# Product-key attention: one-hot key lookup by subtract and minimum of absolutes in place of compare, multiply and sum

## What was changed

A small new operation writes `coded[s, r] = r + topi[s, r] / 256` (32 elements) in the search. In place of the compare and the multiply, one pass over 512 elements subtracts the winner's rank from every coded value, and the reduction takes the minimum of the absolute values in place of the sum. What is left is the key over 256, so the last operation multiplies by 256 where it only added the head's offset.

```diff
+    CODE = 256.0
+        coded = sb("coded", [P, PS, TOP])
...
                 mix(7)
+                need(i2)
+                v.scalar_tensor_tensor(coded[:, :, :], topi[:, :, :], 1.0 / CODE,
+                                       iota16[:, :].unsqueeze(1).to_broadcast([P, PS, TOP]),
+                                       ALU.mult, ALU.add)
...
-                hot1 = step(v.tensor_tensor(hot[:, :, :, :], finr[:, :, :].unsqueeze(3).to_broadcast(both),
-                                            iota16[:, :].unsqueeze(1).unsqueeze(1).to_broadcast(both),
-                                            ALU.is_equal))
+                near = step(v.tensor_tensor(hot[:, :, :, :],
+                                            coded[:, :, :].unsqueeze(2).to_broadcast(both),
+                                            finr[:, :, :].unsqueeze(3).to_broadcast(both), ALU.subtract))
                 mix(12)
-                need(hot1)
-                need(i2)
-
-                hot2 = step(v.tensor_tensor(hot[:, :, :, :], hot[:, :, :, :],
-                                            topi[:, :, :].unsqueeze(2).to_broadcast(both), ALU.mult))
                 mix(13)
-                need(hot2)
+                need(near)
                 keys = step(v.tensor_reduce(part[:, :, :].rearrange("p s k -> p (s k)"),
-                                            hot[:, :, :, :].rearrange("p s k r -> p (s k) r"), AX.X, ALU.add))
+                                            hot[:, :, :, :].rearrange("p s k r -> p (s k) r"), AX.X, ALU.min,
+                                            apply_absolute_value=True))
...
-                v.tensor_scalar(rowi[:, q, :], rowf[:, :], hoff[:, bass.ds(h, 1)], None, ALU.add)\
+                v.tensor_scalar(rowi[:, q, :], rowf[:, :], CODE, hoff[:, bass.ds(h, 1)], ALU.mult, ALU.add)\
                     .then_inc(rows_ready, 1)
```

## The program it belongs to

```python
scores, idx = jax.lax.top_k(sim, PK_TOPK)              # two lists of 16 of 128 keys
idx0 = idx[0]
idx1 = idx[1] * NUM_KEYS
index = (idx0[..., :, None] + idx1[..., None, :]).reshape(b, n, HEADS, PK_TOPK * PK_TOPK)
score = (scores[0][..., :, None] + scores[1][..., None, :]).reshape(b, n, HEADS, PK_TOPK * PK_TOPK)
final_scores, pk_idx = jax.lax.top_k(score, FINAL_TOPK)
final_indices = jnp.take_along_axis(index, pk_idx, axis=-1)   # ranks of the winners -> table rows
final_scores = jax.nn.softmax(final_scores, axis=-1)
...
ind = indices + offsets[None, None, :, None]
k = jnp.einsum('bnhk,bnhkd->bnhd', kv_scores, keys_table[ind])
v = jnp.einsum('bnhk,bnhkd->bnhd', kv_scores, values_table[ind])
...                                                    # causal attention over all rows, times Wo
```

## Baseline

| | kernel before |
|---|---|
| median of 3 runs | 4807.15 us |
| span of the profiled execution | 4809.8 us |
| busy: DVE (VectorE) / POOL (GpSimd) | 3483.8 us (72%) / 3365.7 us (70%) |
| busy: PE (TensorE) / ACT (ScalarE) | 2831.4 us (59%) / 1772.3 us (37%) |
| first gather / last gather starts | 382.5 us / 4761.9 us |
| one gather on POOL, min / median / max | 942 / 946 / 2826 ns |
| POOL's wait for the row numbers (`rowi`, L871) | 401.0 us in 60 waits, the first of them 380.3 us |

### One profiled run, no edit

The page is one execution under the profiler, slowest core; times in us unless marked ns, Lnnn a source line. Parts: engine busy times, 40 slices in busy tenths (PEclk is TensorE's granted clock), DMA queues, the critical chain, the costliest instruction groups (busy, mean ns, idle before and its releaser), DMA issues.

```text
span 4809.8 us, 54888 instructions
## 1 busy us (share of the span) xinstructions
PE 2831.4 (59%) x14056; PEld 2118.1 (44%) x14056; DVE 3483.8 (72%) x12219; ACT 1772.3 (37%) x3962; POOL 3365.7 (70%) x3341
## 2 busy tenths in 40 slices
PE   5883456734666456744666356744567356754567
PEld 4772245523454334533455234533445234533445
DVE  5887677866777677766777667776777677776774
ACT  3552234522344234522344234522344123432344
POOL 0006777777777777777777777777777777777774
PEclk9996578966788578966788678966789568876789
DMA  4642333333333333333333333333333333333332
GB/s 118 156 128 75 101 102 99 102 101 99 101 101 102 101 99 100 101 100 100 101 100 102 102 100 100 101 101 99 100 100 101 101 100 100 101 102 104 105 102 68
DMA packets 172647, 489.83 MB, mean 102 GB/s; under 512 B 54797, under 2 KB 61579, under 8 KB 169003
## 3 DMA queue, kind: packets, MB, share of 16 engines
q0 software_dynamic: 159744, 436.42, 31.0%
q1 hardware_dynamic: 12586, 49.92, 4.0%
HBM read 484.42 MB, written 1.70 MB: 101 GB/s over the span
## 4 chain that ended last, share of the span: by engine, by line
POOL 65%; issue 22%; PE 6%; DVE 4%; DMA 1%; ACT 1%; POOLq 0%; SPq 0%; DVEq 0%; ACTq 0%
POOL gath L297 65%; PE psO L376 2%; PE psQ L376 2%; PE psT L363 1%; DMA gath<-in_kv_table,rowi 1%; DVE kvm L919 1%; ACT prT L491 1%; PE psO L440 0%; DVE hot L859 0%; DVE rneg L941 0%; DVE part L863 0%; PE psS L457 0%; PE psS L338 0%; DVE rowi L871 0%; DVE hn L695 0%
## 5 line engine op out<-in xcount | busy, mean ns | idle before, releaser
L297 POOL DMA_INDIRECT gath<-in_kv_table,rowi x3328 | 3364.1, 1011 | 1396.5 <-issue 995.5
L919 DVE SCALAR_TENSOR_TENSOR kvm<-gath,wmix,kvm 128x256 f32<-128x256 f32 x3120 | 1488.7, 477 | 773.0 <-DMA gath<-in_kv_table,rowi 763.5
L440 PE MATMUL psO<-val,prT 128*128 128x128 f32 x5616 | 1016.9, 342 | 1220.5 <-ACT prT L491 1220.3
L440 PEld LDWEIGHTS psO<-val,prT 128*128 128x128 f32 x5616 | 924.7, 250 | 1290.8 <-ACT prT L491 1290.4
L457 PE MATMUL psS<-keyT,qT 128*128 128x512 f32 (+3 forms) x1568 | 835.9, 684 | 117.7 <-ACT keyT L491 117.7
L491 ACT ACTIVATE prT<-psT 128x512 f32<-128x512 f32 (+3 forms) x966 | 502.5, 547 | 595.2 <-PE psT L423 477.3
L491 ACT ACTIVATE srow<-psS 128x512 f32<-128x512 f32 (+3 forms) x784 | 427.3, 552 | 545.8 <-PE psS L457 459.0
L457 PEld LDWEIGHTS psS<-keyT,qT 128*128 128x128 f32 x1568 | 306.2, 224 | 564.8 <-issue 265.0
L423 PE MATMUL psT<-ident,prow 128*128 128x128 f32 x2808 | 484.5, 308 | 0.0
L570 ACT ACTIVATE fexp<-fin,fneg 128x16 f32<-128x16 f32 x208 | 63.9, 307 | 1021.0 <-DVE fneg L832 1020.8
L941 DVE TENSOR_REDUCE rneg<-srow 128x1 f32<-128x128 f32 (+12 forms) x208 | 404.2, 1943 | 12.7 <-ACT srow L491 12.7
(11 more groups left out here) (125 smaller groups left out, 3701.3 us busy)
## 6 DMA issues: line engine op xcount, KB each, us to landing
gath<-in_kv_table,rowi POOLq DMA_INDIRECT x3328, 2.7
gath<-in_adj SPq DMA_DIRECT2D x26, 1455.6 KB, 8.3
gath<-in_adj SPq DMA_DIRECT2D x25, 207.9 KB, 9.1
out_x<-xs SPq DMA_DIRECT2D x25, 64.0 KB
wpk<-in_wqpkT SPq DMA_DIRECT2D x1, 512.0 KB, 5.7
kpk<-in_keysT SPq DMA_DIRECT2D x1, 512.0 KB, 7.3
Wqs<-in_Wq SPq DMA_DIRECT2D x1, 512.0 KB, 19.5
Wos<-in_Wo SPq DMA_DIRECT2D x1, 512.0 KB, 20.7
```

The lines of the kernel that those rows point to most:

```text
L297: pool.indirect_dma_start(gath[:, q, k, :], None, kv_table, bass.IndirectOffsetOnAxis(ap=rowi[:, q, k:k + 1], axis=0))\
L440: one = mm(psO[:, 0:D], prT[:, g % 2, b * P:(b + 1) * P], val[:, j, :], start=(j == 0), stop=(j == t % NT))
L919: one = v.scalar_tensor_tensor(dst, gath[:, q, k, :], wmix[:, q, k:k + 1], dst, ALU.mult, ALU.add)
```

## Expected

The prediction took GpSimd's gathers, stretched by VectorE operations, as the bound. One pass less was worth about 22 us, the new operation gave back 1 to 2, so 4807 - 20 = 4787 us, range 4758 to 4811.

## Timing with the edit

New time over old: 0.9933, so faster.

The changed kernel takes 4771.76 us (median of 4 runs, 4768.77 to 4778.19) against 4805.53 us for the kernel before in the same series (4803.89 to 4807.65): a ratio of 0.9933, 95% interval 0.9919 to 0.9947, or 34 us less.

What follows compares the result with a forecast made beforehand.

Steps and rivals of the forecast that it cites:

- the side: Whole kernel: faster by over 0.2%, chance 0.60; within 0.2%, 0.28; slower by over 0.2%, 0.12.
- the cause: GpSimd's gathers: one of two VectorE passes of 0.68 us that stretch them is taken away, about 22 us.
- the sum: Whole kernel: about 22 us gained, 1 to 2 us given back, so 4807 - 20 = 4787 us.
- GpSimd as the bound, and VectorE's shortening worth nothing in itself: Chain that ended last: gathers and their gaps make 87%; VectorE's own shortening only adds idle time there.
- Two-input operations hold a gather, reductions don't: VectorE beside gathers: operations with two tensor inputs seem to hold a gather until they end (1.50 against 0.95 us), reductions not.
- One pass met at a random moment, 0.11 us a step, 22 us: The removed 0.68 us pass: 0.19 us a step at random, scaled to 0.11; over 208 steps about 22 us.
- The new small operation gives back 1 to 2 us: The new 32-element operation: estimated at 0.17 us like the one at L867, gives back 1 to 2 us.
- The additions fall at other moments: Gathers starting just behind additions: 0.16 us more a step, 33 us, giving 4820 us; slower by over 0.2% had 0.12.
- the way to the slow side: Additions shifted by the missing pass: 33 us more, giving 4820 us; slower by over 0.2% had chance 0.12.

## Review

### Why the prediction was right on the side and the cause, and too small in the sum

**The main cause of the 34 us.** GpSimd's gathers set the end, and VectorE's operations with two inputs in SBUF hold them off. The change lowered the gathers' total stretch over their usual 946 ns from 215.8 to 177.5 us; their waits didn't change. It came in three parts, which can be read from kernels that undid one at a time. (SBUF and PSUM are the two on-chip memories; matmuls write to PSUM. Addition k is the weighted addition of piece k of the 16 gathered pieces, counted from 0; the coding operation is the new small one that writes `coded`.)

- A pass like the multiply put back into the changed kernel, with both inputs in SBUF, gave 4819.05 us, 11.7 us above the 4807.31 us of the kernel before measured beside it. With its small input in PSUM, of the same length and at the same place, it gave 4799.84 us. So the pass's own hold was worth 19 us.
- That second kernel is 7.5 us below the kernel before, the changed kernel 33.8 us below the one measured beside it. The 26 us between are those that the pass cost by pushing additions 13 and 15 into the way of the next gathers: their stretch is 36.8 us with the pass and 8.2 without. A pass of nearly the same length put ahead of the subtract cost nothing (4767.72 us): the moment, and not VectorE's work, is what is paid for.
- The 11.7 us by which the kernel with the pass put back is slower than the kernel before are what the rest of the change costs. Most of it is the coding operation, which delays addition 9 by 0.1 us: moved to another place it left 4760.80 us, 11 us below the changed kernel, or 14 when each is set against the kernel before measured beside it.

The three steps lead from the kernel before to the changed one, so they add up: 11.7 - 19.2 - 26.3 is -33.8 us, and the larger part of it is a shift of other operations.

**GpSimd as the bound, and VectorE's shortening worth nothing in itself.** Right. Idle time ahead of the gathers was 1396.5 us before and 1395.6 after, and the gathers' busy time fell by 38.3 us. A VectorE pass added ahead of the subtract, where it holds nothing, cost no time.

**Two-input operations hold a gather, reductions don't.** Right for operations with both inputs in SBUF, too wide for the others. With only the compare's iota moved to PSUM, the kernel before fell from 4807.31 to 4741.69 us, and a gather that started with the compare took 0.95 us instead of 1.50. With one input of the subtract in PSUM and the coding operation moved, the changed kernel came to 4720.57 us, 40 us below the move alone. Of 304 gathers that asked (about 0.13 us after their start, an estimate) during the largest-score reductions none was held. The Trainium skill, "SBUF — State Buffer", section "Who interferes with whom", says that a VectorE instruction with two SBUF inputs contends with a GpSimd instruction that reads SBUF, and that one with a single SBUF input, outside the two-port modes, doesn't. The traces agree: 1.50 us beside the compare with both inputs in SBUF against 0.95 us with one in PSUM, and 0.95 us beside a 3.21 us reduction; the gather reads its row numbers from `rowi`, which lies in SBUF. That the two engines meet at a read port they share is the page's; the runs show that it hangs on where the operand lies.

**One pass met at a random moment, 0.11 us a step, 22 us.** This step failed, and that its number lies near the 19 us measured is luck. Moments are not random: the first of the two passes stretched 146 gathers by 72.4 us in all, the second 45 by 18.7, so a pass of the kernel before cost 46 us on average, twice the estimate. What went is in effect the second; the surviving subtract, at the first one's place, still costs 66.6 us. With the compare's hold alone taken away, by one input in PSUM, the gain was 66 us, three times the estimate.

**The new small operation gives back 1 to 2 us.** This term was mis-sized: it covers only the operation's own hold, which is 1.2 us. By delaying addition 9 by 0.1 us it raised that addition's stretch from 21.8 to 31.9 us, and moving it away gained 11 to 14 us.

**The additions fall at other moments.** The prediction had this only as the way to the slow side, with 33 us, and put nothing for it into the sum. The mechanism was the right one and nearly as large, 26 us, but on the net it went the other way: additions 13 and 15 came out of the gathers' way (35.9 to 8.2 us), addition 9 went further in (21.8 to 31.9 us). That is why the measured 34 us is larger than the 20 us predicted.

### What to carry to other kernels

Where GpSimd issues indirect gathers back to back, judge a VectorE operation by its operands' places and not by its length: one SBUF input moved to PSUM was worth 66 us in a kernel that kept all its work, about twice the change studied here. When two engines keep step with each other, an operation's price can lie more in what it does to the moments of those behind it (26 us here) than in its own hold (19 us); count from the timeline, request by request, before averaging over random meetings. A filler with the same length that can't hold the other engine, once behind and once ahead of the point in question, tells length from hold from moment.

### What the runs showed of the hardware that was not expected

- A held gather ends 0.82 us after the operation that holds it, whatever its length: seen behind additions of 0.48 us and passes of 0.68 us alike, within 0.04 us for 99% of the gathers held. One that started 0.06 us ahead of the subtract was held as well (1.57 us).
- Gathers and VectorE fall into step. In the changed kernel the subtract holds 148 gathers in 208 steps, though it covers 0.68 us of a 1.25 us interval, and behind it addition 9 of the next step holds 154, addition 13 only 4.
- Not explained: an addition does not hold a gather from its start on. In the kernel before, of the gathers that asked while an addition alone was running, none of 118 in its first 0.15 us was held, and 545 of 554 later than 0.25 us. The passes over 512 elements held gathers that asked earlier than that, in the changed kernel all 13 in the first 0.15 us.
- Left open: with the extra pass ahead of the subtract the kernel was 4 us faster than the changed kernel, or 7 us when each is set against the kernel before measured beside it; the subtract held 137 gathers instead of 148 there. No run tells why.
